# Row sums of six embeddings: from GpSimd accumulation to TensorE column tiles in a recurrent recommender

## The edit

GpSimd keeps the four products and the later normalising, and loses the accumulation. ScalarE squares the six tiles, in halves of 512 columns, one in each of the first twelve half steps of the second layer. TensorE sums each tile and its square over the partitions with a column of ones: four matmuls into four 32-column tiles of bank 7 (two halves of the sum, two of the squares), accumulated over six half steps from N = 73 on. So that bank 7 is free, both halves of the second layer use bank 6 for the n product of h, and that product waits until VectorE has read the bank. The sums in the first dense tile go, and ScalarE and VectorE read the sums from the four tiles of bank 7.

```diff
+SUMMED = 6
+SUMS_FROM = 2 * T + 13
...
-        acc = work[:, 8 * B:10 * B].rearrange("p (k b) -> p k b", k=2)
-        sq = E[:, 0].rearrange("p t e -> p (t e)")
+        squares = [work[:, k * B:(k + 1) * B] for k in (7, 8, 9, 11)]
+        squares += [spare[:, 0:B], onehot[:].rearrange("p s b -> p (s b)").bitcast(F32)]
...
 # GpSimd
-            x0, x1 = REFERENCE_TILES[0:2]
-            link(G.tensor_tensor(acc[:, 0, :], XH[:, x0, :], XH[:, x1, :], ALU.add))
-            link(G.tensor_tensor(acc[:, 1, :], XH[:, x0, :], XH[:, x0, :], ALU.mult))
-            link(G.tensor_tensor(sq, XH[:, x1, :], XH[:, x1, :], ALU.mult))
-            for x in REFERENCE_TILES[2:6]:
-                link(G.tensor_tensor(acc[:, 1, :], acc[:, 1, :], sq, ALU.add))
-                link(G.tensor_tensor(acc[:, 0, :], acc[:, 0, :], XH[:, x, :], ALU.add))
-                link(G.tensor_tensor(sq, XH[:, x, :], XH[:, x, :], ALU.mult))
-            G.tensor_tensor(acc[:, 1, :], acc[:, 1, :], sq, ALU.add).then_inc(s_acc, 1)
-
             pool.wait_ge(s_fx, 6)
+            pool.wait_ge(s_rows, 1)
...
 # TensorE
+            def row_sums(k):
+
+                pe.wait_ge(s_sq, 2 * k + 2)
+                for q, src in enumerate((XH[:, REFERENCE_TILES[k], 0:CW], XH[:, REFERENCE_TILES[k], CW:B],
+                                         squares[k][:, 0:CW], squares[k][:, CW:B])):
+                    last = nc.tensor.matmul(ps[32 * q:32 * q + 1, 7, :], ones[:], src, start=(k == 0),
+                                            stop=(k == SUMMED - 1), tile_position=(0, 32 * q), skip_group_check=True)
+                if k == SUMMED - 1:
+                    last.then_inc(s_rows, 1)
...
                 for c in range(C):
                     x_product(1, c, S * 2 + c, (xs[:, u, 0, :], xs[:, u, 1, :]), u)
-                    h_product(1, c, S * 2 + c, 1, u)
+                    if SUMS_FROM <= S * 2 + c < SUMS_FROM + SUMMED:
+                        row_sums(S * 2 + c - SUMS_FROM)
+                    h_product(1, c, S * 2 + c, 0, u)
...
-                if k == 3:
-
-                    pe.wait_ge(s_acc, 1)
-                    for j in range(2):
-                        for half in range(2):
-                            last = nc.tensor.matmul(ps[0:1, 2 * j + half, :], ones[:],
-                                                    acc[:, j, half * CW:(half + 1) * CW], start=True, stop=True)
-                    last.then_inc(s_rows, 1)
...
+            pe.wait_ge(s_sum, 4)
             dense1(1, 1, 32, 4, between=lambda: dense2(1, start=True))
...
 # ScalarE
-            chain_steps(1, T // 2, STATS_END)
+            act.wait_ge(s_fe[1], 5)
+            for N in range(2 * T, 2 * T + 2 * SUMMED):
+                new(1, N % 2, N)
+                k, half = (N - 2 * T) // 2, slice(N % 2 * CW, (N % 2 + 1) * CW)
+                nc.scalar.activation(squares[k][:, half], XH[:, REFERENCE_TILES[k], half], ACT.Square).then_inc(s_sq, 1)
+                gates(1, 1 - N % 2, N + 1)
+            chain_steps(1, T // 2 + SUMMED // 2, STATS_END)
...
-            nc.scalar.activation(sum2, ps[0:1, 0:2, :].rearrange("p a b -> p (a b)"), ACT.Square).then_inc(s_sum, 1)
-            nc.scalar.activation(other[R_SQ:R_SQ + 1, :], ps[0:1, 2:4, :].rearrange("p a b -> p (a b)"), ACT.Copy)\
-                .then_inc(s_sum, 1)
+            for half in range(2):
+                cols = slice(half * CW, (half + 1) * CW)
+                nc.scalar.activation(sum2[:, cols], ps[32 * half:32 * half + 1, 7, :], ACT.Square).then_inc(s_sum, 1)
+                nc.scalar.activation(other[R_SQ:R_SQ + 1, cols], ps[64 + 32 * half:65 + 32 * half, 7, :], ACT.Copy)\
+                    .then_inc(s_sum, 1)
...
 # VectorE
-            def head(l, c, N, own=1):
+            def head(l, c, N, own=None):
+
+                own = 1 - l if own is None else own
...
-            dve.wait_ge(s_sum, 2)
+            dve.wait_ge(s_sum, 4)
             V.tensor_copy(other[R_SUM2:R_SUM2 + 1, :], sum2).then_inc(s_sum, 1)
-            V.tensor_tensor(other[R_SECOND:R_SECOND + 1, :], sum2, ps[0:1, 2:4, :].rearrange("p a b -> p (a b)"),
-                            ALU.subtract).then_inc(s_sum, 1)
-            dve.wait_ge(s_sum, 4)
+            V.tensor_copy(sq_row, other[R_SQ:R_SQ + 1, :]).then_inc(s_sum, 1)
+            dve.wait_ge(s_sum, 6)
+            V.tensor_tensor(other[R_SECOND:R_SECOND + 1, :], sum2, sq_row, ALU.subtract).then_inc(s_sum, 1)
```

More of the change, by code:

```diff
@@ L121, in rec_kernel @@
             h = gb("h", [P, 2, C, CW])
-            gb("unused", [P, 12 * P])
+            spare = gb("spare", [P, 12 * P])
             onehot = gb("onehot", [P, 2, B], BF16)
@@ L180, in rec_kernel @@
         feat_rows = XH[:, 6, 0:B // 2].bitcast(BF16)
-        sum2 = h1[0:1, 0, :]
+        sum2, sq_row = h1[0:1, 0, :], h1[0:1, 1, :]
         h2 = h1
@@ L225, in rec_kernel @@
         s_pw = sem("pool_feature_step")
-        s_acc = sem("row_sums_accumulated")
+        s_sq = sem("half_feature_squared")
         s_rows = sem("row_sums")
@@ L1142, in _ @@
             tables(1, 1, None)
-            dve.wait_ge(s_sum, 2)
+            dve.wait_ge(s_sum, 4)
             V.tensor_copy(other[R_SUM2:R_SUM2 + 1, :], sum2).then_inc(s_sum, 1)
-            V.tensor_tensor(other[R_SECOND:R_SECOND + 1, :], sum2, ps[0:1, 2:4, :].rearrange("p a b -> p (a b)"),
-                            ALU.subtract).then_inc(s_sum, 1)
-            dve.wait_ge(s_sum, 4)
+            V.tensor_copy(sq_row, other[R_SQ:R_SQ + 1, :]).then_inc(s_sum, 1)
+            dve.wait_ge(s_sum, 6)
+            V.tensor_tensor(other[R_SECOND:R_SECOND + 1, :], sum2, sq_row, ALU.subtract).then_inc(s_sum, 1)
+            dve.wait_ge(s_sum, 7)
             V.tensor_scalar(other[R_SECOND:R_SECOND + 1, :], other[R_SECOND:R_SECOND + 1, :], 0.5, None, ALU.mult)\
                 .then_inc(s_sum, 1)
-            dve.wait_ge(s_sum, 5)
+            dve.wait_ge(s_sum, 8)
             dve.wait_ge(s_c2, 2)
```

## The computation

```python
sess = _bigru_layer(sess, gru_wih0, gru_whh0, gru_bih0, gru_bhh0)
sess = _bigru_layer(sess, gru_wih1, gru_whh1, gru_bih1, gru_bhh1)
pooled_sess = jnp.max(sess, axis=1)
item_inter = e_item * pooled        # and item_last, item_lc, imp_last
emb_concat = jnp.concatenate([e_item, pooled, e_price, e_city, e_last, e_impidx], axis=1)
s = jnp.sum(emb_concat, axis=1)
sum_sq = (s * s)[:, None]
sq_sum = jnp.sum(emb_concat * emb_concat, axis=1)[:, None]
second = 0.5 * (sum_sq - sq_sum)
x = _bn(concat, bn_g, bn_b)         # concat: the 15 feature tiles
h = jax.nn.relu(x @ w1.T + b1)
h = jnp.concatenate([cont_features, h, sum_sq, sq_sum, second, sq_cont, neighbor_prices], axis=1)
h = jax.nn.relu(_bn(h, bn_g, bn_b) @ w2.T + b2)
return jax.nn.sigmoid(h @ wout + bout)
```

## Where the time went without the edit

| | |
|---|---|
| time, median of 3 runs | 1203.54 us (1201.84 to 1208.61) |
| profiled execution | 1215.17 us, span 1213.4 us |
| mean granted TensorE clock | 0.931 |
| TensorE busy | 997.8 us (82%) |
| VectorE busy | 680.1 us (56%) |
| ScalarE busy | 447.4 us (37%) |
| GpSimd busy | 465.5 us (38%) |

### Profiler output for the unedited kernel

How to read it: one execution, slowest core, us unless ns; L and a number is a source line. 1 busy time by engine, 2 the same in 40 slices (tenths; PEclk the granted TensorE clock), 3 DMA queues, 4 the chain that set the end, 5 groups by cost and what they waited for, 6 DMA issues and landing times.

```text
span 1213.4 us, 14318 instructions
## 1 busy us (share of the span) xinstructions
PE 997.8 (82%) x4955; PEld 443.7 (37%) x4970; DVE 680.1 (56%) x1105; ACT 447.4 (37%) x644; POOL 465.5 (38%) x414
## 2 busy tenths in 40 slices
PE   1676777877599645898679998799979999999996
PEld 0222222222122111224122222122247777777774
DVE  4133233442357323676999999998866434434342
ACT  0333233442344312354345565355652121212122
POOL 6777777777557776201950007910000000000000
PEclk9898888988899877899889999999989999999998
DMA  5999999999999999523113332133401212121110
GB/s 94 110 135 119 91 129 109 84 96 66 63 84 160 109 165 124 95 55 104 70 70 108 135 104 104 70 104 110 172 33 37 74 37 73 37 73 45 65 42 0
DMA packets 44984, 107.96 MB, mean 89 GB/s; under 512 B 13382, under 2 KB 16514, under 8 KB 44936
## 3 DMA queue, kind: packets, MB, share of 16 engines
q0 software_dynamic: 11520, 23.62, 30.7%
q1 hardware_dynamic: 31688, 77.40, 19.4%
q10 hardware_dynamic: 1728, 6.29, 1.3%
HBM read 85.05 MB, written 22.09 MB: 88 GB/s over the span
## 4 chain that ended last, share of the span: by engine, by line
PE 43%; POOL 14%; DVE 13%; DMA 12%; issue 11%; SPq 6%; ACT 1%; DVEq 1%; ACTq 0%
PE ps L619 19%; POOL work L391 14%; DMA work<-in_emb_item,ids_ok 9%; PE ps L492 6%; PE ps L649 4%; PE ps L518 3%; PE ps L527 3%; DMA layer_h_T<-h 3%; DVE work L962 3%; PE ps L496 3%; DVE work L957 3%; DVE work L949 2%; DVE XH L1016 2%; SPq L312 2%; DVE st L1030 2%
## 5 line engine op out<-in xcount | busy, mean ns | idle before, releaser
L391 POOL DMA_INDIRECT work<-in_emb_item,ids_ok x312 | 308.8, 990 | 139.5 <-issue 93.0
L518 PE MATMUL ps<-h,wh 64*64 64x512 f32 x960 | 142.9, 647 | 75.2 <-DVE h L967 75.2
L492 PE MATMUL ps<-work,wx 128*64 128x512 f32 x736 | 200.7, 671 | 1.6 <-ACT XH L786 1.6
L949 DVE SCALAR_TENSOR_TENSOR work<-ps,bhh,XH 128x512 f32<-128x512 f32 x60 | 45.0, 750 | 170.8 <-PE ps L527 111.1
L619 PE MATMUL ps<-x_hi,w_lo 128*128 128x512 f32 x330 | 131.6, 399 | 1.7 <-DVE w_lo L1073 1.7
L527 PE MATMUL ps<-h,wh 64*64 64x512 f32 x480 | 131.8, 628 | 0.0
L619 PE MATMUL ps<-x_hi,w_hi 128*128 128x512 f32 x330 | 129.3, 392 | 0.0
L619 PE MATMUL ps<-x_lo,w_hi 128*128 128x512 f32 x330 | 129.1, 391 | 0.0
L477 PE MATMUL ps<-ident,work 128*128 128x128 f32 x240 | 45.4, 319 | 97.3 <-DMA work<-in_emb_item,ids_ok 73.7
L496 PE MATMUL ps<-work,wx 128*64 128x512 f32 x368 | 99.4, 620 | 0.0
L492 PEld LDWEIGHTS ps<-work,wx 128*64 128x64 f32 x736 | 48.9, 149 | 131.6 <-issue 129.6
(11 more groups left out here) (158 smaller groups left out, 1503.1 us busy)
## 6 DMA issues: line engine op xcount, KB each, us to landing
work<-layer_h_T SPq DMA_DIRECT2D x60, 512.0 KB, 3.9
layer_h_T<-h SPq DMA_DIRECT2D x120, 128.0 KB, 16.3
w1r<-in_w SPq DMA_DIRECT2D x16, 960.0 KB, 4.9
session_x_T<-work ACTq DMA_DIRECT2D x12, 512.0 KB, 20.9
work<-in_emb_item,ids_ok POOLq DMA_INDIRECT x312, 13.2
XH<-session_x_T SPq DMA_DIRECT2D x8, 512.0 KB, 28.6
act_rows<-small_ids SPq DMA_DIRECT2D x60, 64.0 KB, 13.5
w2r<-in_w SPq DMA_DIRECT2D x17, 128.0 KB, 2.1
```

The source lines that it names most:

```text
L391: pool.indirect_dma_start(dst, None, table, bass.IndirectOffsetOnAxis(ap=idx.bitcast(U32), axis=0)).then_inc(done, 16)
L492: nc.tensor.matmul(ps_rz[bank][rows, c, :], wx[l][:, f, gate, :], x[f][:, cols], start=True, stop=False, skip_group_check=True)
L518: last = nc.tensor.matmul(ps_rz[bank][rows, c, :], wh[l][f * H:(f + 1) * H, 0, gate * H:(gate + 1) * H], h[f * H:(f + 1) * H, old, c, :], ...
L949: V.scalar_tensor_tensor(t_buf[:, c, :], ps_hn(c, own), bhh[:, l, 2:3], r[l][:, c, :], ALU.add, ALU.mult)\
```

## On the chip

New time over old: 0.9881, so faster.

The kernel after takes 1190.88 us (median of 6 runs, 1183.32 to 1195.19) against 1203.60 us for the kernel before (6 runs, 1201.84 to 1208.61): the medians differ by 12.7 us, and the ratio, formed from the single runs and not from the medians, is 0.9881, 95% interval 0.9842 to 0.9919. The profiled run of the kernel after took 1183.32 us, its span is 1181.5 us, and its mean granted clock 0.938.

What follows compares the result with a forecast made beforehand. The prediction took TensorE to bound the second layer where GpSimd is quiet and VectorE where GpSimd works. Its terms, -22 + 5.3 - 3.6 = -20.3 us, gave a forecast of 1183 us, range 1177 to 1191.

Steps and rivals of the forecast that it cites:

- GpSimd sets the pace where it works; without it some 22 us go: Second layer: four half steps pass in 40 us beside GpSimd's accumulation; at 4.59 us each they need 18.3, saving about 22.
- Six groups of row sums on overlapping column tiles cost 5.3 us: TensorE, second layer half steps: if four 32-column tiles overlap, a group costs 0.9 us and six cost 5.3 us.
- the first half of the way to a slower kernel that the prediction named: Row-sum tiles run one after another, 21.5 us for six groups; with ScalarE table loads about 1214 us; chance of slower 0.03.
- The first dense tile gives 3.6 us back: First dense tile: the four old sums leave, 3.59 us in which TensorE was busy and VectorE's weight split waited.
- The squares hide beside the gates, without table loads; the one bank for n of h is free: Second layer: ScalarE's twelve half squares fit, over a third of its time free; VectorE reads the bank in time; no cost.
- The sum, 20.3 us: Whole kernel: -22 us from GpSimd, +5.3 for row sums, -3.6 from the first dense tile, giving -20.3 us.

Runs made afterwards that it cites:

- first pair of traces: Profiled runs of the kernel before and the kernel after from the first measurement, nothing else changed; spans 1213.4 and 1181.5 us.
- all eight: Traces: before and after twice each, before without accumulation, after with dead accumulation, dead memsets or sums on one tile; spans 1174.5 to 1213.4 us.
- second traces: Both kernels profiled once more, unchanged; kernel after 1177.24 us (4 runs), kernel before 1196.76 us (10 runs).

## Afterwards

### Why the prediction was right or wrong

The main cause of the gain is that GpSimd no longer runs sixteen operations that read SBUF beside VectorE's cell. With those operations alone taken out of the kernel before, the second layer fell from 321.8 us to 301.1 and the time from 1202.1 us to 1179.7; put back into the kernel after as dead work that nobody waits for, they lengthened its second layer from 305.3 or 307.0 us to 328.2 and took the time from 1177.2 us back to 1201.1.

- *GpSimd sets the pace where it works; without it some 22 us go.* Right: 20.7 to 22.2 us by taking it out, 21.3 to 23.0 by putting it back. The prediction counted half steps and did not name the mechanism. The runs did: VectorE's operations with two SBUF tiles as inputs took 1.2 to 2.7 us beside the accumulation instead of 0.67 to 0.69, those with an input in PSUM and the batch statistics stayed at 0.68 to 0.74; and 32 memsets, 30.4 us of GpSimd that reads nothing, left all at 0.67 to 0.75. The Trainium skill ("SBUF — State Buffer", Who interferes with whom) says so: an instruction of VectorE with two SBUF inputs contends with one of GpSimd that reads SBUF, not with one that only writes it. Both halves of that agree with the numbers above.
- *Six groups of row sums on overlapping column tiles cost 5.3 us.* Right: 0.97 us a group, 5.8 in all; the second layer of the kernel after is 4.1 to 5.8 us longer than that of the kernel before without the accumulation. With the four matmuls sent to one tile a group took 3.53 us and the second layer 322.2, so had the tiles run one after another, the first half of the way to a slower kernel that the prediction named, the gain in that layer would have been gone. The Trainium skill ("TensorEngine Tiling (Array Packing)", Tiling Modes) lists four tiles of 128x32 that run independently; the 0.01 us between the starts of the four tiles, and the 0.97 us of a group against 3.53 on one tile, agree.
- *The first dense tile gives 3.6 us back.* Right: the dense part fell from 320.0 to 316.0 us in the first pair of traces and from 319.0 to 315.9 in the second; no run changed this stage alone.
- *The squares hide beside the gates, without table loads; the one bank for n of h is free.* Right: in the half steps with a square the h products come every 4.59 us, the profile shows as many table loads of ScalarE (five) as before, and the n products of h start 0.91 us behind the rz products in both kernels.
- *The sum, 20.3 us.* By the stages of the traces it is 20.5 and 19.5 us. The medians of the first comparison gave 12.7, and 1190.9 us lies only 0.1 us inside the range of 1177 to 1191. The stages went as the sum said; that this time fell inside the range, and no higher, was luck.

The step that failed is a silent one: the prediction took the sum off the median of the kernel before, as if all that comes ahead of the second layer took a fixed time. The gathers and the first layer, the same instructions in every kernel here, ended at 551 to 572 us. The same kernel after, run again on another occasion, took 1177.2 us instead of 1190.9, and the kernel before, put beside itself, differed by 5.4 us in the median. If the changed stages in the first comparison took what their traces show, then its median run of the kernel after began its second layer near 568 us (1190.9 less the 1183.3 of the profiled run, added to 560.3), and that of the kernel before near 560; this is worked out, not seen, since those runs left no trace. That the change lengthens the first part is not borne out: both kernels began their second layer at 551 to 552 us in their second traces. Why the first runs of the kernel after would have begun it later stays open.

What makes the first part vary was not isolated, but the traces show where it does. In all eight, VectorE's first operation of half step 36 of the first layer (of 0 to 59) begins at 381 to 388 us, and that of half step 48 at 476 to 501 us; the last gathers start at 488 to 513 us. The busy time by stretch (stretch, its length, busy us and instructions of TensorE, of its weight loads, of VectorE, ScalarE and GpSimd, granted clock, DMA share, GB/s), first trace of the kernel before and then its second:

```profile
400.00:500.00 100.00, 54.85 (x270) 14.57 (x266) 33.57 (x52) 24.47 (x37) 60.67 (x61) 0.77 0.89 129
```

```profile
400.00:500.00 100.00, 69.88 (x374) 19.47 (x368) 44.49 (x68) 32.82 (x49) 69.19 (x67) 0.85 0.96 125
```

VectorE gets 52 instructions done in one and 68 in the other, with the DMA engines busy 0.89 and 0.96 of the stretch. Over the whole of the two traces a store of h landed after 16.3 us in one and 11.7 in the other, a gather after 13.2 and 11.7 (medians).

### What to carry to other kernels

Work put on GpSimd because it is idle is not free while VectorE is near its limit: look at the mean time of VectorE's operations with two SBUF inputs in the stretch where GpSimd reads SBUF, and at how many instructions VectorE gets done there, not at its busy share, which was 19.9 us of 20 with 14 instructions and 19.7 with 32.

The kernel after still has such a stretch. From 740 to 760 us GpSimd normalises features, busy 19.55 of 20 us and reading SBUF; VectorE gets 19 instructions done, and the h products come 6.53 us apart (738.34, 744.87, 751.40) instead of 4.59. The same half steps of the kernel before take 6.53 us too. No run took this work off GpSimd, so that moving it would pay is not shown.

A partition sum of a few rows can go to TensorE in four overlapping 32-column tiles at 0.97 us a group of four 512-column f32 matmuls, and a bank has to be free for it.

A gain of 20 us in stages that repeat within 1.7 us can read as 12.7 or 24.9 us in the medians when an unchanged stage ahead of them wanders by 20. Cut both traces at the same instructions before looking for a lost gain.

### What the runs showed of the hardware

GpSimd memsets of 128x1024 f32 (0.95 us each, 32 in a row) ran beside VectorE's two-input operations without lengthening one of them, while additions and products of SBUF tiles of that size lengthened them up to four times (0.68 to 2.72 us). And the same program, put beside itself on the same chip, had medians that differ by 5.4 us with an interval of the ratio (0.9936 to 0.9983) that leaves out 1.
